# Two pairs of blocks joined in a two-layer transformer tower, and a smallest sum in place of a largest share

## What was changed

It takes away two block ends. The programs of both blocks of a pair then stand one behind the other on each engine, with waits added where an engine's second part needs what another's first part made. The banks of the position terms are used in the order 0, 1, 7, 6 instead of 0, 1, 6, 7. In layer 1 the largest share is computed as the reciprocal of the smallest sum, ahead of the reciprocal of all the sums. Definitions of semaphores and helpers move up unchanged.

```diff
-        TERM_BANK = (0, 1, 6, 7)
+        TERM_BANK = (0, 1, 7, 6)
...
                 steps(pool, NT, [(store, 0)])
-                for u in range(2):
-                    pool.wait_ge(v_stored[u], 16 * NT)
...
                 steps(dve, NT, [(keys, 3), (values, 2), (norm, 1), (residual, 0)])
...
-        with nc.Block() as block:
             @block.sync
             def _(sp):
...
+                for u in range(2):
+                    sp.wait_ge(v_stored[u], 16 * NT)
                 load_v(0)
                 load_v(1)
...
             @block.tensor
             def _(pe):
+                pe.wait_ge(h_done, NT)
+                pe.wait_ge(qk_sb, NT)
                 for j in range(S):
+                    if TERM_BANK[j % 4] == 6:
+                        pe.wait_ge(s_sb, NT)
                     wait(pe, t2_sb, j - len(TERM_BANK) + 1)
                     for g in range(2):
                         mm = nc.tensor.matmul(bank[TERM_BANK[j % 4]][:, g * EH:(g + 1) * EH], held(kT_v, g, j),
                                               pqbd[:, g, :, S - 1 - j:2 * S - 1 - j], start=True, stop=True)
                     mm.then_inc(t2_ps, 1)
 
+                pe.wait_ge(xt1, NT)
+                pe.wait_ge(q_apart, 2 * NT)
+                pe.wait_ge(v_sb, NT)
                 for n in range(PAIRS):
...
-                for u in range(2):
-                    pool.wait_ge(v_stored16[u], 32 * PAIRS)
                 pool.wait_ge(am5, 2)
                 nc.gpsimd.partition_all_reduce(peaks[:, P_:P_ + 1], peak[:, P_:P_ + 1], P, RMAX).then_inc(pr5, 1)
...
                 dve.wait_ge(sum5, PAIRS)
+                nc.vector.tensor_reduce(small[:, 0, 0:1], sums.rearrange("p t m -> p (t m)"), AX.X, ALU.min)\
+                    .then_inc(am5, 1)
+                dve.wait_ge(am5, 1)
+                nc.vector.reciprocal(peak[:, P_:P_ + 1], small[:, 0, 0:1]).then_inc(am5, 1)
                 nc.vector.reciprocal(shares, sums).then_inc(inv5, 1)
                 dve.wait_ge(inv5, 1)
-                nc.vector.tensor_reduce(peak[:, P_:P_ + 1], shares.rearrange("p t m -> p (t m)"), AX.X, ALU.max)\
-                    .then_inc(am5, 1)
-                dve.wait_ge(am5, 1)
-                nc.vector.tensor_copy(small[:, 0, 0:1], peak[:, P_:P_ + 1]).then_inc(am5, 1)
                 scales(dve, pr5, sc5, P_, P_ + 1)
...
-        with nc.Block() as block:
             @block.sync
             def _(sp):
                 for n in range(PLACES, PAIRS):
                     sp.wait_ge(o_ps6, n - PLACES + 1)
+                    sp.wait_ge(v_stored16[n % 2], 64 * (n // 2 + 1))
                     load_v16(sp, n)
...
+                dve.wait_ge(sc5, 4)
+                for u in range(2):
+                    dve.wait_ge(v_stored16[u], 32 * PAIRS)
                 unrolled(PAIRS, [(range_of, 4), (divide, 0)])
```

More of the change, by code:

```diff
@@ L456, in tower, with held, by_head, spread @@
         v_stored = [sem(f"v_stored{u}") for u in range(2)]
+        t2_ps, t2_sb, d_ps, summed, pos_stored = (early_sem(n) for n in (
+            "t2_ps", "t2_sb", "d_ps", "summed", "pos_stored"))
+        maxed, lowered, exp_done, massed, shared, p_done, p_turned, p_apart = (early_sem(n) for n in (
+            "maxed", "lowered", "exp_done", "massed", "shared", "p_done", "p_turned", "p_apart"))
+        o_ps, o_kept, o_turned, ot_kept, w_ps, h2, ln2, sdev2, inv2, xn2, x_turned, x_kept, g_ps, g_kept = (
+            early_sem(n) for n in ("o_ps", "o_kept", "o_turned", "ot_kept", "w_ps", "h2", "ln2", "sdev2", "inv2",
+                                   "xn2", "x_turned", "x_kept", "g_ps", "g_kept"))
+        pos_loaded = [early_sem(f"pos_loaded{n}") for n in range(4)]
+        v_clean = early_sem("v_clean")
+        v_ready = [early_sem(f"v_ready{n}") for n in range(RING)]
+        TERM_BANK = (0, 1, 7, 6)
+        PAIRS = S // 2
+        GROUP = 4
+        rounds = xload[:, :, :].rearrange("p u (r k) -> p (u r) k", k=2 * E)
+        def held(buf, g, i):
+            return buf.rearrange("p g (b i) -> p g b i", i=S)[:, g, :, i]
+        def by_head(buf):
+            return buf.rearrange("p (m j) -> p m j", j=S)
+        def spread(buf):
+            return buf.unsqueeze(2).broadcast_to([P, 2 * H, S])
+        def v_slot(n):
+            return v_slots[n % RING].rearrange("p (b k) -> p b k", k=EH)
         with nc.Block() as block:
@@ L1228, in _ @@
                 unrolled(NT, [(copy_qk, 6), (copy_x, 1), (lift, 0)])
+        pr6, pi6, tr6, pt6, o_ps6, o_sb6, st6, am6, par6, sc6 = (sem(n) for n in (
+            "pr6", "pi6", "tr6", "pt6", "o_ps6", "o_sb6", "st6", "am6", "par6", "sc6"))
+        o_all = xnT[:, 0:NT * E].rearrange("p (n e) -> p n e", n=NT)
         qr5, q5, kr5, k5, vr5, v5, s_ps5, maxed5, low5, exp5, sum5, inv5, am5, pr5, sc5 = (sem(n) for n in (
@@ L1380, in _ @@
                 nc.scalar.activation(iota16[:, :], bank[7][:, 0:P], ACT.Copy)
-        pr6, pi6, tr6, pt6, o_ps6, o_sb6, st6, am6, par6, sc6 = (sem(n) for n in (
-            "pr6", "pi6", "tr6", "pt6", "o_ps6", "o_sb6", "st6", "am6", "par6", "sc6"))
-        o_all = xnT[:, 0:NT * E].rearrange("p (n e) -> p n e", n=NT)
-        with nc.Block() as block:
             @block.sync
```

## The computation

```python
out = einsum('bcipjq,ecpq->bije', xp, w) + proj_bias        # embedding

# layer 0: 16 tokens an image, 12 heads of 16
scores = einsum('bhid,bhjd->bhij', q, k)
scores = scores + einsum('bhid,ijhd->bhij', q, pos_k)
scores = scores + einsum('ijhd,bhjd->bhij', pos_q, k)
attn = softmax(scores / sqrt(D * 3.0)); out = einsum('bhij,bhjd->bhid', attn, v)

# layer 1
def fake_quant(x):                                           # one scale for the whole tensor
    scale = max(max(abs(x)) / 127, 1e-8)
    return clip(round(x / scale), -128, 127) * scale
qkv = fake_quant(x) @ fake_quant(w_qkv) + b_qkv
attn = einsum('bhnd,bhmd->bhnm', fake_quant(q), fake_quant(k)) * scale
attn = fake_quant(softmax(attn))
out = einsum('bhnm,bhmd->bhnd', attn, fake_quant(v))
out = fake_quant(out) @ fake_quant(w_proj) + b_proj
```

## Where the time went without the edit

| | |
|---|---|
| time, median of 3 | 780.01 us (779.98 to 780.8) |
| profiled execution: time / span | 780.36 / 778.2 us |
| mean granted TensorE clock | 0.843 |
| TensorE (PE) busy | 644.7 us (83%) |
| VectorE (DVE) busy | 420.2 us (54%) |
| ScalarE (ACT) busy | 268.2 us (34%) |
| GpSimd (POOL) busy | 177.7 us (23%) |

### Its profile

How to read it: one execution, slowest core, us unless ns; L and a number is a source line. 1 busy time by engine, 2 the same in 40 slices (tenths; PEclk the granted TensorE clock), 3 DMA queues, 4 the chain that set the end, 5 groups by cost and what they waited for, 6 DMA issues and landing times. The chain is left out here.

```text
span 778.2 us, 14534 instructions
## 1 busy us (share of the span) xinstructions
PE 644.7 (83%) x4576; PEld 465.9 (60%) x4576; DVE 420.2 (54%) x1102; ACT 268.2 (34%) x653; POOL 177.7 (23%) x190
## 2 busy tenths in 40 slices
PE   6699996949988999999937522696699999999991
PEld 6689995947863555555523211474267777777771
DVE  0156664148737566464666897787644344444440
ACT  0123332416631111111127793652034444344340
POOL 3011211040003000000035252000235445554422
PEclk9799998558978999999975555555699999999997
DMA  9733221245002000000000042889112233222323
GB/s 288 145 95 101 80 77 20 47 116 75 7 1 32 2 1 1 1 0 1 0 0 1 6 49 25 189 232 315 34 38 45 49 49 49 44 45 48 49 21 96
DMA packets 93958, 48.12 MB, mean 62 GB/s; under 512 B 68037, under 2 KB 86630, under 8 KB 93862
## 3 DMA queue, kind: packets, MB, share of 16 engines
q1 hardware_dynamic: 80498, 33.52, 18.3%
q0 software_dynamic: 10048, 11.51, 8.6%
q10 hardware_dynamic: 3348, 2.28, 1.3%
HBM read 35.52 MB, written 13.31 MB: 63 GB/s over the span
## 5 line engine op out<-in xcount | busy, mean ns | idle before, releaser
L1861 POOL DMA_INDIRECT sums_of<-xn,token_i x39 | 61.8, 1584 | 100.0 <-ACT xn L1839 94.6
L1770 PE MATMUL bank<-weights,big 128*128 x468 | 82.7, 327 | 1.4 <-ACT big L1830 1.4
L1022 DVE SCALAR_TENSOR_TENSOR h<-bank,comb,h 128x192 f32<-128x192 f32 x144 | 50.2, 410 | 58.9 <-PE bank L938 58.9
L1770 PEld LDWEIGHTS bank<-weights,big 128*128 128x128 f32 x468 | 75.1, 190 | 2.2 <-issue 2.2
L925 PE MATMUL bank<-xnT,weights 128*128 128x512 f32 x144 | 69.9, 609 | 0.5 <-PEq L624 0.5
L966 ACT ACTIVATE qks<-bank 128x512 f32<-128x512 f32 x36 | 21.5, 597 | 133.8 <-PE bank L929 130.0
L938 PEld LDWEIGHTS bank<-weights,qks 128*128 128x128 f32 x288 | 47.0, 193 | 30.8 <-issue 16.3
L938 PE MATMUL bank<-weights,qks 128*128 128x192 f32 x288 | 57.7, 345 | 4.5 <-DVE qks L1013 3.8
L1745 PE MATMUL bank<-qks,big 128*128 x156 | 57.0, 488 | 0.8 <-ACT big L1816 0.6
L1854 POOL DMA_INDIRECT xnT<-x_rows,token_i x39 | 38.2, 980 | 72.5 <-DVE token_i L1620 60.9
L1830 ACT ACTIVATE big<-bank,b1c 128x128 f32<-128x128 f32 x117 | 34.4, 365 | 46.7 <-PE bank L1759 46.7
(11 more groups left out here) (292 smaller groups left out, 1196.5 us busy)
## 6 DMA issues: line engine op xcount, KB each, us to landing
xload<-in_x SPq DMA_DIRECT2D x16, 384.0 KB, 3.1
weights<-in_L_ffn_W SPq DMA_DIRECT2D x8, 576.0 KB, 7.3
big<-in_L_tok_proj_weight SPq DMA_DIRECT2D x4, 576.0 KB, 8.2
qks<-in_L_ffn_W SPq DMA_DIRECT2D x4, 576.0 KB, 5.8
qks<-in_L_ffn_W SPq DMA_DIRECT2D x12, 192.0 KB, 6.0
v_scratch<-vt POOLq DMA_DIRECT2D x32, 48.0 KB, 2.1
pos_scratch<-big SPq DMA_DIRECT2D x8, 192.0 KB, 1.9
xload<-pos_scratch SPq DMA_DIRECT2D x8, 192.0 KB, 2.9
```

The costliest lines, as they stand in the source:

```text
L1022: nc.vector.scalar_tensor_tensor(tile, bank[6 + k // 2][:, (k % 2) * E:(k % 2 + 1) * E], comb[:, ds(blk * TPB + k, 1), e:e + 1].rearrange( ...
L1770: mm = nc.tensor.matmul(bank[6 + u][:, 0:E], hiddenT[:, u, c * P:(c + 1) * P], w2_all[:, ds(expert, 1), c, :].rearrange("p a n -> p (a n)" ...
L1861: pool.indirect_dma_start(out=sums_of, out_offset=bass.IndirectOffsetOnAxis(ap=token_i[:, t:t + 1], axis=0), in_=xn[:, t % 2, :], in_offse ...
```

## A guess before measuring

The prediction took TensorE at half clock to bound the stage behind the first join (28 us). It summed 780.0 - 3.9 (first join) - 2.9 (second join) - 1.2 (clock at its start) = 772.0 us, range 759.5 to 774.8.

## Timing with the edit

The kernel now needs 0.58% less time.

The joined kernel takes 775.46 us in the median of 7 runs (772.55 to 776.83), the kernel before 779.98 us on the same occasions (777.8 to 780.8). The ratio is 0.9942, with a 95% interval of 0.9928 to 0.9956: 4.5 us less, where 8.0 had been predicted.

What follows compares the result with a forecast made beforehand.

Steps and rivals of the forecast that it cites:

- First join: Between last score matmuls and first position term: without the block end, terms start at about 129.9, 3.9 us less.
- Full clock at the start of the position terms: Position terms: without the gap the clock may stay high, then fall early, saving an estimated 1 us (1.2 in the sum).
- a clock that holds: Stage of position terms and sums: full clock throughout, about 12 us more saved, the range's lower edge; 35% chance.
- Up to the first division: Layer 1, from the reciprocal's start to the first division: 5.79 us becomes some 2.9 us, saving 2.9 us.
- The later stages move along: Behind both joins: later stages depend on semaphores and weight loads started by the moved work, so they start earlier too.

## Looking back

### Why the prediction missed: a drain that only changed its place, and a full clock that gained nothing

The main cause of the measured gain is the first join; the main cause of the shortfall, 3.5 us by the medians, is GpSimd's drain with 1.9 us; another 1.2 us had been expected of TensorE's full clock, which gained nothing. The kernel went from 779.98 to 775.46 us. With the first pair of blocks joined alone it took 775.92 us against 780.53, and the trace shows the gap ahead of the position terms shorter by 4.03 us. The second join with the smallest sum brought the first division 3.09 us nearer to the sums, and 1.90 us of that were lost at the next block end, where GpSimd's drain took 3.10 us in place of 0.47. With one drain of GpSimd put into its idle time ahead of that, the kernel took 773.5 us, against 780.53 for the kernel before.

- **First join, predicted 3.9 us less: right.** The trace has 4.03, and all of it reaches the end (span 774.1 us with this pair alone joined, 778.2 before). The block end there had been held by GpSimd too, which waited for its last stores until 130.8 and then drained for 2.69 us. In the joined kernel that long drain falls at 157.9 to 168.4, while the other engines work until 228, and costs nothing.

- **Full clock at the start of the position terms, predicted 1.2 us less (1 us in an earlier sentence), with 35% for a clock that holds and some 12 us more: this step failed too.** It gave nothing. The clock fell early, as expected: in the joined kernel the first terms ran at 1.00 (2.4 GHz), from 129.59 us until the granted clock fell to 0.50 (1.2 GHz) at 130.89. But the matmuls of the terms started 0.22 us apart at either level (six at full clock here, five in each of three more traces), with weight loads of 0.31 us each, and the terms took 14.3 us (14.2 before). The prediction held this stage to be bound by TensorE's half clock, and at full clock the terms by ScalarE's copies, at some 8 us. In the stretch at full clock neither set the pace: the first copy was still to come when five of the six had started. What sets the 0.22 us stays open, and at the matmuls behind the terms no run had full clock.

  Nor does the fall of the clock go with the gap between the blocks: it fell at 129.2, 130.8, 132.1 and 132.4 us in four traces with the gap, at 130.5, 130.6, 130.8 and 130.9 in four without it. From 127 to 130 us the engine was busy for 1.62 us in the joined kernel (1.42 before), so the thin work at the end of the embedding had been there in both. The Trainium skill, "TensorE: Matmul & The Clock Gate", section "What's actually happening", has the clock follow how busy TensorE has been recently, and names two levels, half when idle and full when busy. The trace agrees on the two levels; it does not agree that a busy engine gets the full one, as TensorE's records stood without a break from 130.9 to 157.8 at 0.50.

- **Up to the first division, predicted 2.9 us less: right in size (3.09), wrong in its account.** It put the 2.1 us of idle time down to the block end itself. With the block ends kept and only the drain moved forward, the gap was 0.32 us. So 1.8 of the 2.12 were GpSimd's drain.

- **"The later stages move along": the step that failed, and the larger miss.** They did, but for one place. The next block end is reached by GpSimd with a maximum over partitions at 489.17 to 489.52 and by VectorE at 490.3, so a drain of 3.10 us lasts until 492.22 and holds everyone: 2.22 us idle in place of 0.32. A drain of 0.47 us would have been done before VectorE. That GpSimd had work owed to it was to be read in the profile before: the drain at the second join, 3.11 us, beside 0.47 us at the block end behind it, under the lines of the two block ends.

The predicted sum with the two terms put right is 780.0 - 4.0 - 3.1 + 1.9 = 774.8 us; the median was 775.46, and the profiled execution, 775.14, is 5.2 us below that of before. The rest is spread: runs of one kernel differ by 3 to 4 us (777.8 to 780.8 before, 772.55 to 776.83 joined). At least part of that is where the clock rises again after the position terms. In the profiled execution of the kernel before it rose 48.2 us after the first position term, in that of the same kernel with one added drain late in layer 1 it rose 44.7 us after it, and there layer 0's experts, which the drain cannot touch, started 1.6 us sooner after that term (96.9 us, not 98.5). Over all eight profiled kernels the rise came 42.9 to 49.7 us after the first term and the experts 96.2 to 99.1 us after it, by and large the sooner the sooner; in the joined kernel it was 49.1 and 98.9. The range, 759.5 to 774.8, ended 0.7 us too low. Either of the two failed terms alone would have left the sum inside it (772.0 + 1.9 = 773.9, 772.0 + 1.2 = 773.2), both together do not (775.1).

### What to carry to other kernels

Before a block end is taken away, read each engine's drain at it and at the block end behind it: what one engine owes there is not removed by the join, it is paid at the next one, and is free only if that engine has slack there. Where GpSimd issues DMAs and then sits idle, an explicit drain in that idle time pays the debt where it costs nothing: 1.9 us here for one line. A shortened path ahead of a barrier helps only as far as it shortens the engine that comes last.

### What the runs showed of the hardware that was not expected

- GpSimd's first drain after DMAs that it issued takes 2.6 to 2.65 us longer than its others: 3.10 to 3.11 us in five traces against 0.47 to 0.50 for the same position behind a maximum over partitions, 10.58 against 7.94 behind memsets. One drain clears it; the next takes 0.47 to 0.50. With the same stores issued by SyncE it takes 0.47. It does not depend on how long ago the DMAs were: the last were issued by 469.2 us and the drain at 489.1 was long all the same. The last four stores landed 2.0 us after their issue (median), so no data were on their way by then. Why it takes that long, no run here shows.
- A block end with no such debt costs VectorE about 0.3 us of idle time here (0.32 in six of eight traces at the block end behind the values of layer 1; 2.22 in the two with the long drain there).
- The granted clock fell within 129.2 to 132.4 us in all eight traces, with a gap of 4 us in TensorE's work and without one.
- The 96x96 float32 matmuls of the position terms, each with a weight load of its own, start 0.22 us apart at a granted clock of 1.00 and of 0.50. A stage in which TensorE is busy all the time at half clock need not be one that the clock holds up.
